# Attention scores regrouped by four 32-row transfers from two queues instead of eight 16-row transfers from one

## The diff under test

The eight transfers of a group become four of 32 rows. A row of `by_query` now stands for head-major order (8 heads, each with 8 queries) where it was query-major, and the constants of the mixing and the output reordering follow. Two of the four are issued by SP, for the first 64 rows of `by_query`; the other two by ScalarE in the new `second_octet`, for group g + 3, behind the copy of line 993 and ahead of the exponentials of group g.

```diff
@@ -723,7 +723,7 @@
         pj_mm = m.count("pj_mm")
         d_out = m.count("d_out")
         g_out = m.count("g_out")
-        turned_in = [m.count(f"turned_in{t}", 16 * H) for t in range(4)]
+        turned_in = [m.count(f"turned_in{t}", 16 * 4) for t in range(4)]
         dd_done = m.count("dd_done")
         fh_done = m.count("fh_done")
         fl_done = m.count("fl_done")
@@ -773,6 +773,7 @@
         new_lo = m.count("new_lo")
         pass_g = m.ctx.enter_context(nc.semaphore("p3_pass_g"))
         pass_s = m.ctx.enter_context(nc.semaphore("p3_pass_s"))
+        pass_a = m.ctx.enter_context(nc.semaphore("p3_pass_a"))
         pass_v = m.ctx.enter_context(nc.semaphore("p3_pass_v"))
 
         block = ctx.enter_context(nc.Block())
@@ -814,8 +815,8 @@
                 if free:
                     sp.wait_ge(mix_mm.sem, mix_mm.done(blk * NG + g - 4))
                     sp.sem_inc(pass_s, 1)
-                for i, hq in ((0, 0), (2, 1), (0, 1), (2, 0), (1, 0), (3, 1), (1, 1), (3, 0)):
-                    sp.dma_start(by_query[hq * 4 + i::H, t], by_head[i * HD + slot:(i + 1) * HD:2, pb, hq]).then_inc(turned_in[t].sem, 16)
+                for hq in range(2):
+                    sp.dma_start(by_query[hq * 32:(hq + 1) * 32, t], by_head[2 * slot::4, pb, hq]).then_inc(turned_in[t].sem, 16)
 
             def work(b, nb, blk, follow, first=False, enter=False, last=False):
 
@@ -992,6 +993,17 @@
                     act.wait_ge(turned_in[t].sem, turned_in[t].done(m))
                 nc.scalar.copy(by_head[:, pb, hq, 0], ps_s[:]).then_inc(d_out.sem, 1)
 
+            def second_octet(blk, g, free):
+
+                t, pb, slot = g % 4, g // 2 % 2, g % 2
+                act.wait_ge(d_out.sem, d_out.done(blk * NG + g + 1 - slot))
+                act.wait_ge(g_out.sem, g_out.done(blk * NG + g + 1 - slot))
+                if free:
+                    act.wait_ge(mix_mm.sem, mix_mm.done(blk * NG + g - 4))
+                act.sem_inc(pass_a, 1)
+                for hq in range(2):
+                    act.dma_start(by_query[64 + hq * 32:64 + (hq + 1) * 32, t], by_head[2 * slot + 1::4, pb, hq]).then_inc(turned_in[t].sem, 16)
+
             def angles(u, pb, hq):
                 act.wait_ge(g_mm.sem, g_mm.done(u))
                 nc.scalar.activation(by_head[:, pb, hq, 1], ps_s[:], ACT.Square, scale=GX).then_inc(g_out.sem, 1)
@@ -1065,6 +1077,8 @@
                         squared(s + 1, (g + 1) % 4, 2 * blk + (g + 1) // 4, (g + 1) % 2, g or not first)
                     if not (last and g >= NG - 5):
                         dots(s + 5, (g + 5) // 2 % 2, (g + 1) % 2, [((g + n) % 4, 2 * blk + (g + n) // 4) for n in (1, 2)] if g % 2 else [])
+                    if not (last and g >= NG - 3):
+                        second_octet(*((blk, g + 3) if g < NG - 3 else (blk + 1, g + 3 - NG)), g > 0 or not first)
                     if g == 6:
                         weight_high(blk)
                     if g == 7 and not first:
@@ -1087,6 +1101,11 @@
                 dots(u, u // 2 % 2, u % 2, [(0, 0), (1, 0)] if u == 4 else [])
                 if u < 4:
                     angles(u, u // 2 % 2, u % 2)
+                if u == 1:
+                    second_octet(0, 0, False)
+                    second_octet(0, 1, False)
+                if u == 3:
+                    second_octet(0, 2, False)
             blocks(act, body)
             part_weights(NB - 1, True)
             denominators(NB - 1)
@@ -1195,9 +1214,9 @@
                 if after:
 
                     dve.wait_ge(ot_done.sem, ot_done.done(blk - 1))
-                nc.vector.tensor_tensor(ot2[:].rearrange("p c m (j y s) -> p (c m j) s y", s=2, y=GS),
-                                        ps_t[:, 0:4].rearrange("p k (j s y) -> p (k j) s y", s=2, y=GS),
-                                        rd[:].rearrange("p k (j s y) -> p (k j) s y", s=2, y=GS), ALU.mult).then_inc(ot2_done.sem, 1)
+                nc.vector.tensor_tensor(ot2[:].rearrange("p c m (j n y) -> p (c m j) y n", y=4, n=OC),
+                                        ps_t[:, 0:4].rearrange("p k (j y n) -> p (k j) y n", y=4, n=OC),
+                                        rd[:].rearrange("p k (j y n) -> p (k j) y n", y=4, n=OC), ALU.mult).then_inc(ot2_done.sem, 1)
 
             def residual(blk, after):
                 dve.wait_ge(pj_mm.sem, pj_mm.done(blk))
@@ -1930,17 +1949,16 @@
         "ident": np.eye(P, dtype=np.float32),
     }
 
-    kinds = lambda v: np.tile(v.reshape(3, H).T, (P // H, 1))
+    kinds = lambda v: np.tile(np.repeat(v.reshape(3, H).T, OC, axis=0), (2, 1))
     eye = np.tile(np.eye(OC, dtype=np.float32), (P // OC, 1))
-    own = np.tile(np.eye(OC, dtype=np.float32).repeat(H, axis=0), (2, 1))
     upper = (np.arange(P) < P // 2).astype(np.float32).reshape(P, 1)
     laid |= {
         "w_proj": i["attn_w_proj"].T.reshape(CK, P, C).transpose(1, 0, 2),
         "b_proj": rows(i["attn_b_proj"]).reshape(P, 1, C),
-        "mix_w": np.tile(i["attn_conv_w"].reshape(H, 3, H).transpose(2, 1, 0), (P // H, 1, 1)),
+        "mix_w": np.tile(np.repeat(i["attn_conv_w"].reshape(H, 3, H).transpose(2, 1, 0), OC, axis=0), (2, 1, 1)),
         "bn": np.stack([kinds(i["attn_bn_" + k]) for k in ("gamma", "beta", "mean", "var")]
                        + [rows(np.stack([i["attn_scale"], i["attn_riem_scale"], i["attn_grassman_scale"]]))], axis=1),
-        "mask": np.stack([own, eye * upper, eye * (1 - upper)], axis=1),
+        "mask": np.stack([eye, eye * upper, eye * (1 - upper)], axis=1),
         "conv_b": np.tile(np.repeat(i["attn_conv_b"], OC), 2).reshape(P, 1),
         "pick": np.tile(np.repeat(np.eye(H, dtype=np.float32).repeat(OC, axis=0), HD, axis=1), (2, 1)).reshape(P, CK, P),
     }
```

## The computation

```python
def attention(x):                                  # x: 8 images x 1024 tokens x 256
    q, k, v = split_heads(x @ w_qkv.T + b_qkv)     # 8 heads x 1024 x 32
    dots = einsum('bhnd,bhmd->bhnm', q, k)
    grass = einsum('bhnd,bhmd->bhnm', qr(q).Q, qr(k).Q) ** 2 * grassman_scale
    a = concatenate([dots * scale, dots ** 2 * riem_scale, grass], axis=1)   # 24 maps
    a = (a - bn_mean) * inv + bn_beta              # one number of each per map
    a = einsum('oc,bcnm->bonm', conv_w, a) + conv_b                          # 24 -> 8
    a = softmax(a, axis=-1)
    return einsum('bhnm,bhmd->bhnd', a, v) @ w_proj.T + b_proj
```

## Baseline

| | |
|---|---|
| median of three runs | 4300.66 us |
| profiled execution, its own time | 4323.71 us |
| its span in the profile | 4321.8 us |
| busy in the span: PE (TensorE), DVE (VectorE), ACT (ScalarE), POOL (GpSimd) | 86%, 66%, 64%, 44% |
| attention stage, first to last mixing | 599.6 to 3763.3 us, after its first groups |
| busy from 2,000 to 3,500 us: PE, DVE, ACT, POOL | 1369.42, 1024.21, 1098.77, 687.67 of 1,500 us |
| share of the 16 DMA engines there, rate, granted TensorE clock | 0.83, 191 GB/s, 0.97 |
| regrouping transfers: number, KB each, issue to landing (min/median/max) | 4096, 128.0, 2.2/2.4/5.3 us |

### One profiled run, no edit

The page is one execution under the profiler, slowest core; times in us unless marked ns, Lnnn a source line. Parts: engine busy times, 40 slices in busy tenths (PEclk is TensorE's granted clock), DMA queues, the critical chain, the costliest instruction groups (busy, mean ns, idle before and its releaser), DMA issues. The chain is left out here.

```text
span 4321.8 us, 129961 instructions
## 1 busy us (share of the span) xinstructions
PE 3721.5 (86%) x45413; PEld 1870.9 (43%) x45413; DVE 2867.2 (66%) x6885; ACT 2765.4 (64%) x4675; POOL 1880.9 (44%) x1519
## 2 busy tenths in 40 slices
PE   7880289989998998999899989998998999859997
PEld 4550144434443444444444444443444444436664
DVE  5667367766766676677666766775767677636664
ACT  1220177767776776777677767776777677636663
POOL 1115244444444444444444444444444444425555
PEclk9995599999998999999999999999999999979998
DMA  3431488888887888788888878888888788657884
GB/s 100 123 110 36 90 179 193 194 193 189 195 191 185 190 190 198 181 193 195 186 191 189 190 182 194 193 194 188 194 189 194 187 192 194 159 148 192 195 191 101
DMA packets 430147, 753.43 MB, mean 174 GB/s; under 512 B 216071, under 2 KB 336824, under 8 KB 362568
## 3 DMA queue, kind: packets, MB, share of 16 engines
q1 hardware_dynamic: 395400, 713.07, 70.1%
q0 software_dynamic: 28608, 33.86, 4.3%
q10 hardware_dynamic: 6016, 5.08, 0.4%
HBM read 123.85 MB, written 94.18 MB: 50 GB/s over the span
## 5 line engine op out<-in xcount | busy, mean ns | idle before, releaser
L909 POOL TENSOR_TENSOR p_f_l<-p_by_query,p_f_h 128x1024 f16<-128x1024 f32 x512 | 1094.2, 2137 | 1211.7 <-DVE p_f_h L1137 1210.4
L1141 DVE TENSOR_REDUCE p_mx<-p_ps_a 128x1 f32<-128x512 f32 x1024 | 701.9, 685 | 237.1 <-PE p_ps_a L1395 233.2
L1374 PE MATMUL p_ps_s<-p_keys,p_q_s 96*32 96x512 f16 x8192 | 645.0, 392 | 166.9 <-ACT p_by_head L993 70.2
L993 ACT COPY p_by_head<-p_ps_s 128x1024 f32<-128x1024 f32 x512 | 518.4, 1013 | 374.5 <-DMA p_by_query<-p_by_head 199.4
L1037 ACT ACTIVATE p_p<-p_ps_a,p_st 128x512 f32<-128x512 f32 x1024 | 699.0, 689 | 45.5 <-DVE p_st L1146 30.0
L1189 DVE COPY p_pt<-p_ps_t 128x1024 f32<-128x1024 f32 x512 | 621.5, 1214 | 71.0 <-PE p_ps_t L1408 71.0
L997 ACT ACTIVATE p_by_head<-p_ps_s 128x1024 f32<-128x1024 f32 x512 | 524.9, 1025 | 182.6 <-PE p_ps_s L1374 177.5
L1408 PE MATMUL p_ps_t<-p_ident,p_p 128*128 128x128 f32 x4096 | 569.6, 283 | 25.1 <-DVE p_q_s L1234 21.3
L1395 PE MATMUL p_ps_a<-p_dd,p_mixer 64*64 64x512 f32 x4096 | 563.9, 621 | 0.0
L1408 PEld LDWEIGHTS p_ps_t<-p_ident,p_p 128*128 128x128 f32 x4096 | 447.1, 143 | 257.7 <-issue 175.6
L1004 ACT ACTIVATE p_dd<-p_by_query 128x1024 f32<-128x1024 f32 x512 | 541.0, 1057 | 1.3 <-DMA p_by_query<-p_by_head 1.3
(11 more groups left out here) (214 smaller groups left out, 5296.5 us busy)
## 6 DMA issues: line engine op xcount, KB each, us to landing
p_by_query<-p_by_head SPq DMA_DIRECT2D x4096, 128.0 KB, 2.4
p_wt<-weights_d SPq DMA_DIRECT2D x78, 512.0 KB, 4.1
p_rows<-sorted_d SPq DMA_DIRECT2D x39, 520.0 KB, 6.2
p_q_s<-parts_d SPq DMA_DIRECT2D x384, 32.0 KB, 1.8
p_keys<-parts_d SPq DMA_DIRECT2D x24, 512.0 KB, 7.5
h_d<-p_hc SPq DMA_DIRECT2D x64, 128.0 KB, 1.7
v_d<-p_vs SPq DMA_DIRECT2D x64, 128.0 KB, 1.9
parts_d<-p_qt_hi SPq DMA_DIRECT2D x64, 128.0 KB, 2.4
```

The source lines that it names most:

```text
L909: nc.gpsimd.tensor_tensor(f_l[:, k], by_query[:, t, 0], f_h[:, k], ALU.subtract).then_inc(fl_done.sem, 1)
L993: nc.scalar.copy(by_head[:, pb, hq, 0], ps_s[:]).then_inc(d_out.sem, 1)
L1141: nc.vector.tensor_reduce(mx[:, g % 2, x:x + 1], ps_a[:, g % 2, x], AX_X, ALU.max).then_inc(mx_done.sem, 1)
L1374: last_mm = pe.matmul(ps_s[i * HD:(i + 1) * HD, mh], q_s[:, g // 4, kind, g % 2 * 4 + i, g // 2 % 2 * HD:(g // 2 % 2 + 1) * HD], keys[:, g ...
```

## Expected

It took TensorE, the regrouping transfers and their issuing to run close together in attention, with hardly any slack on the synchronising queue. 4300.7 - 64 + 10 = 4247, predicted as 4245 us, range 4150 to 4430 us.

## Timing with the edit

The edit cost 18.7% of the run time.

The changed kernel takes 5118.5 us, the median of four runs (5079.14 to 5130.82), beside 4303.49 us for the kernel before on the same chip: 1.187 times as long, with a 95% interval of 1.179 to 1.195. The profiled execution of the changed kernel took 5079.14 us, its span is 5077.3 us.

The account below looks back on a forecast made before the run.

Parts of the forecast that it names:

- the bytes stay, so I count 64 us as gained: Attention stage: fewer issues on the synchronising queue, bytes unchanged, remove TensorE's 64 us wait for ScalarE's copy into by_head.
- three things that run close together: Attention stage: TensorE, 91% busy; regrouping transfers, 1 MB a group; and their issuing, 5.13 us of about 5.4 us a group.
- The strongest way to the other side: ScalarE does not compute while issuing: 0.8 us a group, half reaching TensorE, costs 205 us; about 4440 us; slower had 0.36.
- the 10 us left for the remainder and for late halves: ScalarE's two added issues a group, 1.28 us, nearly all hidden behind line 993's copy; 10 us covers the rest and late landings.
- That the synchronising queue's issues hold the transfers up: Attention stage: 5.13 us of issues in about 5.4 us a group leave hardly any slack to recover time lost at block ends.
- Late second halves: Attention stage: second halves of a group's transfers, issued by ScalarE, may land late; covered within the 10 us allowance.

## Review

### Why the prediction was wrong

The main cause: each new transfer writes 32 neighbouring rows of `by_query`, where an old one wrote every eighth row, and the DMA engines move such rows more slowly. Their rate at full share, which means GB/s divided by the share of time that they were busy, fell from 230 to 150 GB/s; the mean time of one 8 KB row on an engine rose from 0.57 to 0.87 us. From 600 us on, the attention stage of the kernel before moved about 604 MB (3,163 us at 191 GB/s); at the 154 GB/s measured in the stage after the change that takes some 3,920 us, and the stage took 3,942. From its first to its last mixing the stage grew from 3,235 to 4,012 us, by 776; the whole profiled spans differ by 755.5.

The evidence is four runs: the kernel before with nothing changed but the rows written, to 16 neighbours a transfer, took 4945.65 us (1.146 of before, 0.82 us a row); with nothing changed but the rows read, 4331.54 us (0.38 us a row); the new layout in 16-row transfers took 4330.89 us with every other row written and 5205.54 us with neighbours, all from one queue. That 32 neighbours in one transfer are slow for the same reason as 16 is inferred from their like rates (158 GB/s at full share from one queue, against 148 and 159 for 16).

- *The step that failed* is "the bytes stay, so I count 64 us as gained", the 64 us being what TensorE waited for ScalarE's copy behind these transfers. It took the price of a byte as fixed. The prediction had named the transfers as one of three things that run close together, and still gave them no term. In the trace before, the engines had a share of 0.83 at 191 GB/s, so by that share a fifth more time per byte fills them (1 / 0.83 = 1.20); it became half as much again. The forecast of 4245 us with an upper end of 4430 us had no case for this.
- *The strongest way to the other side*, that ScalarE does not compute while it issues, priced at about 4440 us, was not what happened. The trace after shows the two issues starting 0.20 us into a 1.01 us copy. But only what the copy covers is hidden: with the old rows and four issues on ScalarE, 2.42 us of issuing put 1.66 us into its order, and that kernel took 4649.77 us (1.078 of before). With two issues 1.12 us long, ScalarE stood idle behind the copy for 102.7 us in 2,500, in pieces of about half a microsecond. So the 10 us left for the remainder and for late halves was too small as well, though this is not the main cause.
- *That the synchronising queue's issues hold the transfers up* is borne out, but not shown by itself. When rows that pass faster were sent, the engines' share fell from 0.83 to 0.74 (every other row written) and 0.59 (only the rows read changed), and the time did not fall, nor did ScalarE's wait for regrouping transfers (153.9 us in 2,500 before, 152.7 and 167.0 then): before the change, the engines were not the limit. With the old rows split between two queues that wait fell to 15.8 us, and TensorE's wait for the copy behind it from 50.9 to 12.8. That kernel was also 7.8% slower, which by itself gives a queue more time. The gain was lost again to ScalarE's own issues: TensorE's wait for ScalarE's other copy rose from 12.9 to 195.2 us.
- *Late second halves* were no main part: with all four 32-row transfers on the synchronising queue the kernel took 5026.0 us (1.165 of before), against 5118.5 us (1.187) with two of them on ScalarE. The two points between them cover ScalarE's issues, its later issue and the second queue together; they were not separated.

What stays open is how neighbouring rows slow the engines. The Trainium skill, page "SBUF — State Buffer", section "Door 1: The DMA port swizzle", says that the rate depends on how many of 16 ports the partitions of a transfer reach: by its formula, 4 for 16 neighbours, 8 for 16 rows two or eight apart. The 16-row runs here agree in which are slow (148 and 159 GB/s per full share with neighbours written; 230, 257 and 322 for the others), but the count does not tell the last three apart. By that count 32 neighbours also reach 8 ports, as every other row of the same 32 does, yet they moved 158 GB/s against 257; here the measurement decides, and the count of ports in a whole transfer is not enough. The packet records show the rows going out 16 at a time, and behind the first three rounds, in the first 9 us of the transfers, a row takes 1.02 to 1.07 us in the changed kernel and 1.03 to 1.08 us with 16 neighbours a transfer. That fits a reading in which the rows written at the same moment count; which rows those are is not recorded, and it was not tried.

### What to carry to other kernels

When a change regroups transfers between rows of SBUF, price it by bytes over rate at full share (GB/s divided by the DMA share), take that rate from a run with the new rows, and ask which rows one transfer writes; fewer and larger transfers gained nothing here, because they made neighbours travel together. By a DMA share of 0.83, a fifth more time per byte makes the transfers the limit. Issues moved to a computing engine are free only as far as the instruction ahead of them runs on: here two fitted nearly, and four cost 7.8%.

### What the runs showed of the hardware that was not expected

- At the same 190 to 191 GB/s the share of the DMA engines was 0.83, 0.74 or 0.59, by the rows read and written, with times within 0.5% of the kernel before. Between 0.83 and 0.59 only the rows read differ: a row of 8 KB took an engine 0.57 us on the mean where a transfer read every other row of 32, and 0.38 us where it read every fourth row of 64. A high share is not a full measure of what is left.
- The slow rate of neighbouring rows sets in only after the first rows. By the packet records, the first 16 rows that the changed kernel sent took 0.32 to 0.33 us each, the next 16 took 0.71 to 0.94, and those behind them, in the first 9 us of these transfers, 1.02 to 1.07.
- An issue took about as long for 32 rows (medians 587 ns on the synchronising queue, 561 ns on ScalarE's) as for 16 (589 ns).
- With the engines full, other transfers of the stage that the change did not touch landed later too: the loads of `q_s`, 32 KB each, took 8.3 us from issue to landing in place of 1.8, those of `hb`, 128 KB each, 8.3 in place of 2.2.
